# Attention block with a routed feed-forward: rows split into fp16 parts in SBUF and turned by DMA transposes, shared tiles spread over the route steps

### What does this kernel compute?

```
x: (32, 128, 512) f32;  ctx: (32, 128, 512) f32;  lengths: (32,)
x = x + attention(layernorm(x), ctx, ctx, lengths)      # 8 heads of 16 over the 128 axis, 512 queries, 512 keys
h = layernorm(x).reshape(4096, 512)                     # the feed-forward works on 4096 tokens
shared = silu(h @ shared_gate_w) * (h @ shared_up_w) @ shared_down_w       # 512 -> 256 -> 512
top_val, top_idx = top_k(h @ router_w, 2)                                  # 8 experts
p = sigmoid(top_val)
y = sum over the two experts e of:  (silu(p*h @ gate_e) * (p*h @ up_e)) @ down_e
x = x + shared + y
```

### Which lines change?

The normalised rows of a tile are split into high and low fp16 halves as rows in SBUF (ScalarE makes the high half, VectorE the low one), 128 x 1024 fp16, and one DMA transpose issued by SyncE turns both halves; router and shared expert both read the turned fp16 tile. The router's weights are split into high and low like the others, so a router tile is 12 fp16 matmuls. The TensorE turns, the fp32 copy and both PSUM copies of a route tile are gone; expert tiles keep their TensorE turns. The shared tiles are spread: 23 of them over the 32 route steps, the last 9 in steps 32 to 40. x2 loads are issued eight steps ahead instead of six. The first three row tiles are normalised and split on VectorE in attention's last batch, with their scales on GpSimd. In both parts the hidden tile is turned one step later, and its down matmuls follow two steps behind gate/up. The down weights' preparation starts four steps later (step 16). GpSimd gathers before it adds in the expert part.

```diff
-LEAD = 9
-X_RING = 17
-AHEAD = 4
+HOLD = 9
+FFN_STEPS = B + HOLD
+SHARED_BY = tuple((s + 1) * (B - HOLD) // B if s < B else s + 1 - HOLD for s in range(FFN_STEPS))
+TILE_AT = tuple(n - 1 if n > (SHARED_BY[s - 1] if s else 0) else None for s, n in enumerate(SHARED_BY))
+X_RING = 20
+X_AHEAD = 8
+AHEAD = 5
+ROW_AHEAD = 2
+ROW_RING = 3
+XT_FIRST = 3
-D_FROM = 12
+D_FROM = 16
+FINISH_AT = (1, 4, 6, 8)
...
+    def turn_rows(sp, t):
+        if t < XT_FIRST:
+            sp.wait_ge(first_steps, 3 * (t + 1))
+        else:
+            sp.wait_ge(row_low, t - XT_FIRST + 1)
...
+        if t >= XT_RING:
+            sp.wait_ge(gu_done, t - XT_RING + 1)
+        sp.dma_start_transpose(out=xt_at(t), in_=rows[:, t % ROW_RING]).then_inc(xt_loaded[t % ROW_RING], 16)
...
+        for s in range(FFN_STEPS):
+            j = TILE_AT[s]
+            if live(s + X_AHEAD):
+                load_x2(sp, s + X_AHEAD)
+            if live(s + ROW_AHEAD) and s + ROW_AHEAD >= XT_FIRST:
+                turn_rows(sp, s + ROW_AHEAD)
+            if s in FINISH_AT:
+                finish(FINISH_AT.index(s))
...
+            if j is not None and live(j - 3):
+                write_out(j - 3)
...
+    def first_rows(dve):
+        for t in range(XT_FIRST):
+            high, low = rows[:, t, 0:D], rows[:, t, D:]
...
+            nc.vector.tensor_scalar(xn[:, t % XN_RING], x2_at(t), norms[:, t, 0, 0:1], norms[:, t, 0, 1:2],
+                                    ALU.mult, ALU.add).then_inc(first_steps, 1)
...
         def low(t):
-            dve.wait_ge(xt_high, t + 1)
-            V.tensor_tensor(xt[:, t % XT_RING, 1], turn_at(t).rearrange("k (c t) -> k c t", c=DC),
-                            xt[:, t % XT_RING, 0], ALU.subtract).then_inc(xt_low, 1)
+            dve.wait_ge(row_high, t - XT_FIRST + 1)
+            V.tensor_tensor(rows[:, t % ROW_RING, D:], xn[:, t % XN_RING], rows[:, t % ROW_RING, 0:D], ALU.subtract)\
+                .then_inc(row_low, 1)
...
+        def high_rows(t):
+            act.wait_ge(row_normed, t - XT_FIRST + 1)
+            turned(act, t - ROW_RING)
+            nc.scalar.activation(rows[:, t % ROW_RING, 0:D], xn[:, t % XN_RING], ACT.Copy).then_inc(row_high, 1)
...
         def router(t):
-            pe.wait_ge(xt_copied, t + 1)
+            turned(pe, t)
...
-            for c in range(DC):
-                last = nc.tensor.matmul(logits_of(t), xt_32[:, t % 2, c], keep["router"][:, c],
-                                        start=(c == 0), stop=(c == DC - 1))
+            for x_part, w_part in WHOLE:
+                for c in range(DC):
+                    last = nc.tensor.matmul(logits_of(t), xt_at(t)[:, x_part * DC + c],
+                                            keep["router_16"][:, w_part, c * E:(c + 1) * E],
+                                            start=(x_part + w_part + c == 0), stop=(x_part == 1 and c == DC - 1))
...
-        for s in range(B + LEAD):
-            j = s - LEAD
-            if live(s):
-                turn(s)
-            if live(j):
-                gate_up(j)
-            if live(s):
-                router(s)
...
+        for s in range(FFN_STEPS):
+            j = TILE_AT[s]
+            g, r = divmod(s - GROUP, GROUP)
+            if j is not None:
+                gate_up(j)
+            if live(s):
+                router(s)
...
+            if j is not None:
+                if live(j - 1):
+                    turn_hidden(j - 1)
+                if live(j - 2):
+                    down(j - 2)
```

More of the change, by code:

```diff
@@ L769, in sum_weight @@
             for n in range(first, GROUP_END[g]):
-                last = nc.tensor.matmul(turn_ps[:, :], ones_16[:, :], w_squares[:, n % W_RING],
+                last = nc.tensor.matmul(turn_ps[:, 0:W_COLS[n]], ones_16[:, :], w_squares[:, n % W_RING, 0:W_COLS[n]],
                                         start=(n == first), stop=(n == GROUP_END[g] - 1))
@@ L846, in first_buffers @@
         "xn": sb("f_xn", [P, XN_RING, D], F32),
-        "xt_32": sb("f_xt_32", [P, 2, DC, P], F32),
+        "rows": sb("f_rows", [P, ROW_RING, 2 * D], F16),
+        "xt": sb("f_xt_first", [P, XT_FIRST, 2 * DC, P], F16),
         "stats": sb("f_stats", [P, 2, 6], F32),
@@ L866, in first_buffers, with later_buffers @@
         "ones_32": sb("p_ones_32", [P, P], F32),
+        "count": sb("p_count", [P, 2, 1, E], BF16),
+        "wait_i": sb("p_wait_i", [P, TILES + 2], I32),
+        "shared_scale": sb("p_shared_scale", [P, 4], F32),
+        "d_powers": sb("d_powers", [P, 2, E], F32),
+    }
+def later_buffers(nc, ctx):
+    sb = lambda name, shape, dt: ctx.enter_context(nc.sbuf_tensor(name, shape, dt))
+    return {
+        "down": sb("f_down", [P, E * FC * D], F32),
+        "x2": sb("f_x2", [P, X_RING - X_FIRST, D], F32),
+        "gate": sb("f_gate", [P, 2, F], F32),
+        "hid": sb("f_hid", [P, 2, F], F32),
+        "hid_t": sb("f_hid_t", [P, 2, 2, FC, P], F16),
+        "top_val": sb("f_top_val", [P, B, 8], F32),
+        "top_idx": sb("f_top_idx", [P, B, 8], U32),
         "which": sb("p_which", [P, 2, GROUP, TOP], F32),
@@ L891, in first_buffers @@
         "prob": sb("p_prob", [P, TILES], F32),
[L892 to L915, removed]
     }
@@ L928, in feed_forward @@
     xn = first["xn"]
-    xt_32 = first["xt_32"]
+    rows = first["rows"]
     stats = first["stats"]
@@ L935, in feed_forward @@
     norms = first["norms"]
-    top_val = first["top_val"]
-    top_idx = first["top_idx"]
+    top_val = later["top_val"]
+    top_idx = later["top_idx"]
     iota_i = first["iota_i"]
@@ L948, in feed_forward @@
     ones_32 = first["ones_32"]
[L949 to L952, removed]
+    which = later["which"]
+    chosen = later["chosen"]
+    either = later["either"]
+    group_count = later["group_count"]
     count = first["count"]
[L954 to L968, removed]
-    wait_i = first["wait_i"]
[L970 to L974, removed]
+    spot = later["spot"]
+    picked = later["picked"]
+    slot_f = later["slot_f"]
+    slot = later["slot"]
+    pad_f = later["pad_f"]
+    pad_slot = later["pad_slot"]
+    tiles_f = later["tiles_f"]
+    tiles_b = later["tiles_b"]
+    ends = later["ends"]
+    row_f = later["row_f"]
+    row_u = later["row_u"]
+    owned = later["owned"]
+    onehot = later["onehot"]
+    vals = later["vals"]
+    diagonal = later["diagonal"]
+    wait_i = first["wait_i"]
+    wait_f = later["wait_f"]
+    ids_f = later["ids_f"]
+    slot_val = later["slot_val"]
+    prob = later["prob"]
+    tables = later["tables"]
     shared_scale = first["shared_scale"]
-    d_sums = first["d_sums"]
-    d_norm = first["d_norm"]
-    d_tmp = first["d_tmp"]
+    d_sums = later["d_sums"]
+    d_norm = later["d_norm"]
+    d_tmp = later["d_tmp"]
     d_powers = first["d_powers"]
-    d_scale = first["d_scale"]
-    d_unscale = first["d_unscale"]
-    xt = later["xt"]
+    d_scale = later["d_scale"]
+    d_unscale = later["d_unscale"]
     gate = later["gate"]
@@ L997, in x2_at, with xt_at, gathered_at, turn_at @@
         return first["x2"][:, k] if k < X_FIRST else later["x2"][:, k - X_FIRST]
-    def rows_at(i):
+    def xt_at(j):
+        k = j % XT_RING
+        return first["xt"][:, k] if k < XT_FIRST else later["xt"][:, k - XT_FIRST]
+    def gathered_at(i):
         return first["x2"][:, i % G_RING]
+    def turn_at(i):
+        return (vals_bank if i % 2 == 0 else plan_ps)[:, :].rearrange("k (c t) -> k c t", c=DC)
     def y_at(i):
         return later["x2"][:, i % Y_RING]
+    down_ps = ps("f_down_ps", [P, 2, D], F32)
     gu_ps = ps("f_gu_ps", [P, 2, 2 * F], F32)
-    down_ps = ps("f_down_ps", [P, 2, D], F32)
     ht_ps = ps("f_ht_ps", [P, 2, 512], F32)
+    vals_bank = ps("f_vals_ps", [P, 512], F32)
     plan_ps = ps("f_plan_ps", [P, 512], F32)
[L1009 to L1016, removed]
+    def logits_of(t):
+        bank = plan_ps if t % 2 == 0 else vals_bank
+        return bank[:, E * (t % 8):E * (t % 8 + 1)]
     places_of = lambda g: plan_ps[:, 256 + 32 * (g % 2):256 + 32 * (g % 2 + 1)]
@@ L1030, in feed_forward @@
     rstd_ready = sem("r_rstd_ready")
[L1031 to L1035, removed]
+    first_steps = sem("r_first_steps")
+    row_normed = sem("r_row_normed")
+    row_high = sem("r_row_high")
+    row_low = sem("r_row_low")
+    xt_loaded = [sem(f"r_xt_loaded{k}") for k in range(ROW_RING)]
     logits_done = sem("r_logits_done")
@@ L1073, in feed_forward @@
     prob_done = sem("p_prob_done")
-    rows_loaded = [sem(f"e_rows_loaded{k}") for k in range(G_RING)]
+    x_normed = sem("e_x_normed")
+    x_turned = sem("e_x_turned")
+    xt_high = sem("e_xt_high")
+    xt_low = sem("e_xt_low")
+    gathered = [sem(f"e_gathered{k}") for k in range(G_RING)]
     y_done = sem("e_y_done")
@@ L1104, in sync @@
         sp.wait_ge(before["pv_done"], STEPS * B)
[L1105 to L1111, removed]
+        for t in range(X_FIRST, X_AHEAD):
+            load_x2(sp, t)
+        for s in range(FFN_STEPS):
[6 more added lines that the diff above has]
```

(129 more changed lines are left out.)

259 lines of the change are left out of this document (133 added, 126 removed).

### What did one profiled run look like?

The page is one execution under the profiler, slowest core; times in us unless marked ns, Lnnn a source line. Parts: engine busy times, 40 slices in busy tenths (PEclk is TensorE's granted clock), DMA queues, the critical chain, the costliest instruction groups (busy, mean ns, idle before and its releaser), DMA issues.

```text
span 1308.7 us, 26993 instructions
## 1 busy us (share of the span) xinstructions
PE 1185.7 (91%) x9144; PEld 497.0 (38%) x9153; DVE 895.7 (68%) x1411; ACT 917.0 (70%) x1361; POOL 848.4 (65%) x1110
## 2 busy tenths in 40 slices
PE   2888999999999989999999877989999999999996
PEld 0222222223222322332323354555555555555553
DVE  6987899899989979999999464656643333333332
ACT  1686798899989878889888843657345555556553
POOL 6455566885699898999982266468525555555553
PEclk9998899999999989999999857999999999999998
DMA  4377755465555555655554661332135666666665
GB/s 128 101 242 228 218 161 160 141 179 152 168 143 178 151 163 142 184 155 168 171 143 124 185 222 33 94 86 66 50 107 98 121 117 111 120 112 119 124 115 73
DMA packets 129356, 181.72 MB, mean 139 GB/s; under 512 B 29950, under 2 KB 63742, under 8 KB 129224
## 3 DMA queue, kind: packets, MB, share of 16 engines
q1 hardware_dynamic: 110632, 142.26, 36.9%
q0 software_dynamic: 18592, 37.73, 16.4%
HBM read 109.15 MB, written 70.24 MB: 137 GB/s over the span
## 4 chain that ended last, share of the span: by engine, by line
PE 44%; DMA 19%; issue 11%; POOL 10%; ACT 7%; DVE 4%; SPq 3%; POOLq 1%; ACTq 0%; DVEq 0%
PE o_ps L758 16%; DMA out_dram<-f_x,ids_all 15%; PE score_ps L739 8%; PE score_ps L720 8%; PE f_gu_ps L1759 4%; ACT probs L636 4%; PE f_down_ps L1779 3%; PE f_plan_ps L1747 2%; DVE neg_max L567 2%; ACT o_sb L643 2%; POOL f_x_first L1289 2%; SPq L262 1%; DMA stack<-nm_rows 1%; POOL list_dram L1236 1%; PE turn_ps L697 1%
## 5 line engine op out<-in xcount | busy, mean ns | idle before, releaser
L567 DVE TENSOR_REDUCE neg_max<-score_ps 128x2 f32<-128x1024 f32 x512 | 606.8, 1213 | 68.0 <-PE score_ps L720 63.6
L636 ACT ACTIVATE probs<-score_ps 128x1024 f32<-128x1024 f32 x512 | 522.1, 1023 | 97.4 <-PE score_ps L739 90.6
L758 PE MATMUL o_ps<-probs,v_t 128*32 128x256 f32 x4096 | 334.0, 398 | 18.3 <-ACT o_sb L643 16.6
L720 PE MATMUL score_ps<-stack 48*128 48x512 f16 x1024 | 205.9, 399 | 42.9 <-DMA stack<-split_dram 27.4
L739 PE MATMUL score_ps<-stack 50*128 50x512 f16 x1024 | 203.2, 393 | 7.8 <-DMA stack<-nm_rows 6.1
L1308 POOL DMA_INDIRECT out_dram<-f_x,ids_all x71 | 112.4, 1583 | 133.9 <-ACT f_x L1666 64.1
L1838 PE MATMUL f_gu_ps<-gate_up,f_xt 128*128 x852 | 195.5, 379 | 0.0
L758 PEld LDWEIGHTS o_ps<-probs,v_t 128*32 128x32 f32 x4096 | 83.0, 108 | 160.4 <-issue 152.4
L739 PEld LDWEIGHTS score_ps<-stack 50*128 50x128 f16 x1024 | 49.2, 93 | 207.3 <-issue 114.1
L1377 DVE TENSOR_TENSOR f_hid_t<-f_ht_ps,f_hid_t 128x256 f16<-128x256 f32 x103 | 43.7, 424 | 118.1 <-ACT f_hid_t L1617 118.1
L1516 DVE SCALAR_TENSOR_TENSOR f_hid<-f_gu_ps,up_scale_all,f_gate 128x256 f32<-128x256 f32 x71 | 34.3, 483 | 129.9 <-ACT f_gate L1657 129.9
(11 more groups left out here) (248 smaller groups left out, 1613.1 us busy)
## 6 DMA issues: line engine op xcount, KB each, us to landing
stack<-split_dram SPq DMA_DIRECT2D x384, 64.0 KB, 2.3
split_dram<-split_sb SPq DMA_DIRECT2D x64, 256.0 KB, 3.6
o_dram<-o_sb SPq DMA_DIRECT2D x128, 128.0 KB, 4.0
x_in<-in_x_dram SPq DMA_DIRECT2D x32, 256.0 KB, 3.6
ctx_sb<-in_ctx_dram SPq DMA_DIRECT2D x32, 256.0 KB, 3.9
gate_up<-in_L_ffn_gate_up_w_dram SPq DMA_DIRECT2D x8, 1024.0 KB, 6.7
num<-o_dram SPq DMA_DIRECT2D x32, 256.0 KB
x_again<-in_x_dram SPq DMA_DIRECT2D x32, 256.0 KB
```

What stands on the lines that cost most here:

```text
L567: nc.vector.tensor_reduce(neg_max[:, t % 2, pair // 2, :, column_of:column_of + 1], score_ps[:, (2 * n) % SCORE_RING], AX.X, ALU.max, nega ...
L636: nc.scalar.activation(probs[:, n % PROBS_RING], score_ps[:, slot], ACT.Exp, scale=1.0 / SCORE_SCALE)\
L720: last = nc.tensor.matmul(score_ps[:, (2 * n) % SCORE_RING, half], stack[rows, t % 2, 0, pair, g * P:(g + 1) * P], stack[rows, t % 2, 1, p ...
L758: last = nc.tensor.matmul(o_ps[row:row + SLOT, cols], v_t[:, t % 2, g, 2 * pair + half, :], probs[:, n % PROBS_RING, half, q * L // 2:(q + ...
```

### How fast was the old version?

| what | value |
|---|---|
| median of 3 runs | 1312.11 us (1309.6 to 1312.29) |
| the profiled execution: its own time | 1310.46 us |
| its span | 1308.7 us |
| PE busy | 1185.7 us (91%) |
| DVE busy | 895.7 us (68%) |
| ACT busy | 917.0 us (70%) |
| POOL busy | 848.4 us (65%) |
| DMA bytes | 181.72 MB, mean 139 GB/s |
| fp32 router and turn steps (first to last router matmul) | 745.0 to 928.5 us |
| expert gate/up matmuls (first to last start) | 971.6 to 1293.3 us |

### What was expected?

It took the route and shared stage as what changes, TensorE limiting only its middle: 150 + 41 + 10 us, about 201, 25 less than before; about 3 us given back makes 1290 us, range 1264 to 1322.

### Did it help?

The kernel needs nearly the same time, 0.33% less.

| what | before | after |
|---|---|---|
| median of 20 runs | 1311.84 us | 1306.89 us (1301.31 to 1312.85) |
| ratio, 95% interval | | 0.9967 (0.9953 to 0.9981) |
| the profiled execution: its own time | 1310.46 us | 1301.67 us |
| its span | 1308.7 us | 1299.2 us |
| PE busy | 1185.7 us | 1153.1 us |

The kernel is 0.33% faster, 5 us, where 22 were forecast. The profiled execution lies near the fast end of the 20, so its 9.5 us of span are more than the typical gain. It shows the shape of the result: TensorE lost 32.6 us of busy time, and the program got less than 10 us shorter, so more than 20 us of the saving turned into waiting.

A forecast was written before the change was run, and what follows sets the result against it.

The forecast's parts named there:

- Attention and the expert tiles keep their time: Before and after the route and shared stage, TensorE work stays; no more than a few microseconds expected from either.
- the deeper lag: At the kernel's end; with three row tiles on VectorE in attention's last batch, it gives back about 3 us.
- TensorE's own work in a route step falls to about 3.9 us: Route steps: 23/32 of a shared tile plus about 0.8 us of router, against 4.69 us for gate/up, router and down before.
- 32 steps at 4.7 us, and 10 us for the start and the list writes: Route steps: 150 us, VectorE and GpSimd shrinking less than TensorE; 10 us more for start and GpSimd's list writes.
- 34.5 us as the router's wait before: Early in the stage before the change: the router waited 34.5 us for ScalarE's copy of the turned tile.
- Nine steps at 4.6 us, 41 in all: The stage's other nine of 41 steps, put at 4.6 us each, 41 us in the sum.
- The list writes in one piece: GpSimd's list writes, still done in one piece, share 10 us of the stage with the start.
- The named risk, the transposes' rate: Route steps: transposes one after another at 6.5 us make 208 us, stage about 259, kernel 1345; slower given 0.20.
- sum of 201 us for the stage: First router matmul to first expert weight load: 150, 41 and 10 us, about 201, 25 less than before.

### Why was the prediction wrong: the direction held, the size was four times too large?

The main cause of the measured outcome: the change took 32.6 us of busy time off TensorE, but three holds on other engines kept the route and shared stage, from the first router matmul to the first expert matmul, at 219.3 us. The costliest was that GpSimd makes the low halves of the down weights among its list writes. With them made on VectorE and nothing else changed, the kernel ran at 0.9828 of the time before instead of 0.9967, and the stage took 201.7 us. That move ends ScalarE's wait for GpSimd and also takes 18.6 us of work out of GpSimd's queue; their shares are not shown. The other two holds, the load of the DMA transposes and the row scales behind GpSimd's list writes, returned 0.33% (plain copies in place of the transposes, nothing turned) and 0.44% (scales on VectorE, without their reciprocal square root) when each was taken away alone, and 1.3% together. With all three gone the ratio was 0.9678. None of these edits was tried in the kernel before, so how much it would have gained from them too stays open.

- **Attention and the expert tiles keep their time: right.** The first router matmul starts at 740.7 us (745.0 before; 741.1 to 748.4 in the experiments, none of which touches attention), and the expert gate/up groups take 320.9 us (321.7). The end after the last of them grew by 2.9 us, as the forecast had for the deeper lag.
- **TensorE's own work in a route step falls to about 3.9 us: right in kind.** The router was priced at about 0.8 us: its 12 fp16 matmuls take 0.45 us where eight fp32 ones took 0.79, and the turns of 0.85 to 0.96 us are gone. An undisturbed step with a shared tile took 4.44 us (5.35 before), and all route steps without the three holds 4.25 on average.
- **32 steps at 4.7 us, and 10 us for the start and the list writes: wrong; this term failed first.** From the first to the last router matmul lie 31 steps, by these terms 156 us (31 x 4.7 + 10). They took 168.2 us, which is 5.43 a step with everything in it, 5.92 before. The forecast read VectorE and GpSimd as loads (so many busy microseconds in 20) and left out in which order each engine takes its work. ScalarE's staging of down weights waits up to 7.8 us for GpSimd, which stands in four list writes; behind it wait the row tile's high half, then in VectorE's queue its low half, and behind that the expert choice for which TensorE waits 12.7 us. Before, the same staging waited 5.3 us at most in that stretch, and in ScalarE's order it stood behind the tile's PSUM copy, so the turned tile didn't wait for it: from 880 to 900 us TensorE was busy for 17.5 us, after the change for 6.5. That the order alone makes this difference was not tried. The forecast also read 34.5 us as the router's wait before; that sum counts weight loads (19.0) and matmuls (15.5) of mostly the same pauses.
- **Nine steps at 4.6 us, 41 in all: too small.** From the last router matmul to the first expert matmul lie these and most of one route step, 46 us at most by the forecast's terms; 51.1 us passed, 43.1 before. The change starts the down weights four steps later. Before, all 16 low halves were done at 920 us, ahead of the last router matmul at 928.5; now eight of them lie behind it, among GpSimd's last list writes, and the last list write starts 30.0 us after that matmul instead of 17.8. The first expert matmul follows the last list write by 19.5 to 23.4 us in every kernel with the change, so the lists' end goes with the stage's end. With the low halves on VectorE the end took 43.4 us, also in the run without the other two holds; with only those two removed it stayed 52.4. That the four steps alone do this was not tried.
- **The list writes in one piece:** spreading the 16 pad writes over 16 steps gave 0.31% more, barely resolved by the intervals, with the transposes still filling that stretch. Their share of the 10 us was not measured by itself.
- **The named risk, the transposes' rate: a real cost, wrong in form.** They never ran one after another at 6.5 us. They landed after 6.4 us in the median and 15.9 at most, took about 2.5 us of all sixteen DMA engines each against 0.9 for a plain copy (estimates from the queue's share of 235 us), and brought the DMA share of 740 to 860 us from 0.42 to 1.06. That delays single tiles and starves TensorE in places, and didn't make the kernel slower than before.

The forecast's sum of 201 us for the stage came out in the run with the low halves moved to VectorE (201.7 us). The costliest thing that the reading left out is the work for the down weights in the queues of ScalarE and GpSimd.

On the transposes, the Trainium skill's page "Advanced Engine Details and Errata", section "X-Bar Transpose (TRN2)", says that transpose DMAs are as fast as regular ones, at about 90% of a copy's bandwidth. These runs differ: a 256 KB tile took about 2.5 us of the sixteen engines turned and 0.9 us copied, within SBUF and beside other traffic, and the measurement decides.

### What carries over to other kernels?

When the busiest engine is relieved, list for every other in-order engine what stands ahead of the critical tile's next instruction and what that waits for; a small job behind slow queue entries can cost more than the change gains. Here moving 16 subtractions of 1.16 us returned 18 us, where the change had gained 5. Two late inputs of one tile can hide each other: removing either gave a quarter to a third of what removing both gave, so a weak result of one experiment is no acquittal. Price a DMA transpose in engine time beside the other traffic, not by its latency.

### What did the runs show of the hardware that was not expected?

- A DMA transpose of 128 x 1024 fp16 inside SBUF took about 2.5 us of all sixteen DMA engines under this load (about 100 GB/s), a plain copy of it 0.9 us; both are estimates from the queue's share of 235 us. The 32 transposes raised packets under 512 B from 29950 to 63742, about 1056 for each tile.
- Its issue holds SyncE for 1.25 us where the copy's takes 0.47, and for 4.44 and 7.55 us at 785 and 791 us, with the DMA share at 1.06 and 1.27. SyncE issued the next transfer only after that, at 790.1 and 798.9 us.
- After pauses TensorE's granted clock was low. It was 0.50 from 886 us on in the pause of 12.7 us, and the 12 gate/up matmuls at 894.6 us took 5.28 us, 2.75 at the full clock, so the pause cost 2.5 us more after it had ended. Short waits did the same: 5.28 us at 771.3 us after the router had waited 2.82 us for its rows, and at 833.0 us after 3.87 us.
